# A last layer in another order: half 0's feed-forward moved behind both softmaxes, PSUM banks given out by stage, identity products between the PE's steps

## The chip, the cores and the metric

One core of a Trainium2 chip runs the whole program. The metric is device time in microseconds. The kernel before takes 263.65 us, the median of three runs (263.55 to 263.95). One further execution, under the profiler, took 260.92 us; its instructions span 259.1 us of that.

## The reference

1024 rows of 128 numbers (32 samples of 32 rows) go through four layers in float32: a feed-forward chosen per sample, a rotation, a mixture of experts with two experts per row, and at the end a transformer layer. Only the last one is touched:

```python
x = _ln(src) * (1.0 + scale) + shift
q = (x @ Wq + bq).reshape(B, S, N_HEAD, HEAD_DIM).transpose(0, 2, 1, 3)   # k, v alike
scores = jnp.einsum('bhqd,bhkd->bhqk', q / math.sqrt(HEAD_DIM), k)
scores = scores + attention_bias
scores = jnp.where(src_mask, -jnp.inf, scores.astype(jnp.float32))
probs = jax.nn.softmax(scores, axis=-1).astype(v.dtype)
ctx = jnp.einsum('bhqk,bhkd->bhqd', probs, v)
...
x = x + (ctx @ Wo + bo)
h = _ln(x) * g2 + beta2
ff = _gelu2(h @ W1 + b1) @ W2 + b2
return x + ff
```

## The kernel before

The rows are eight tiles of 128. Half 0 is tiles 0 to 3, half 1 tiles 4 to 7. The experts' layer (30 blocks of 128 rows, 15 for each half) works on half 0 first, so that half 0's queries, keys and values of the last layer are made between half 1's blocks. What follows the last block, the part from about 185 us on, is a pipeline over tiles that four engines share. Each engine has its own program, in a fixed order written out by hand at the end of its function; an engine waits at an instruction until the semaphores it names have been raised, and everything behind it on that engine waits too.

A tile t goes through these steps (names as in the code). Norm of the experts' result: `add_rows` (DVE), `norm3` (POOL), `rows3` (DVE), `n3_turn` (PE transposes), `x3` (DVE, scale and shift). Queries and keys: `query_key` (PE, two products; then ACT writes the keys, one instruction per group of heads), `queries_by_head` (POOL). `values` is one step per half. Softmax: `scores` (PE, four products), the bias and the row maximum (DVE), `subtract` (POOL), `exps` (ACT), `transposed` (DVE). Then `context` (PE, 16 small products), `divide` (DVE), `ctx_turn` (PE), `ctx_out` (ACT), `x4` (PE, two products), `stats4` (DVE), `norm4` (POOL), `rows4` (DVE, two instructions), `n4_turn` (PE), `h4_scale` (ACT), `ffn_up` (PE, four products), `ffn_gelu` (ACT, four Gelus), `ffn_down` (PE, four products), `result` (DVE), and a transfer of 64 KB to the output (SP).

Before the change each tile of half 0 runs to its end while half 1's norm and queries are made. A tile's `x4`, its transposes and its `ffn_down` lie in one PSUM bank, and half 1's scores use the banks of half 0's tiles again: `scores(4)` to `scores(7)` wait for `result(0)` to `result(3)` (`out_ready`). ACT alternates between Gelu, used by `ffn_gelu`, and Exp, used by `exps`; a change of function costs a table load there.

`keep_busy(out, n)` (L1245) issues n products of the identity with itself into a bank that is free. Before the change it is called in layer 0 only.

## Time and profile before

| | us |
|---|---|
| median of 3 runs | 263.65 |
| profiled execution | 260.92 |
| its span, first to last instruction | 259.1 |
| last layer alone, from the first half-0 scores (185.32) to the end | 73.8 |
| PE without work while half 1's scores wait, 222.3 to 230.0 | 7.7 |
| PE at half clock, within 193 to 204 and 227 to 244 | about 27 |

### The profile page before, as it was taken

To read this page: it belongs to the slowest core of one execution; us is meant where nothing else is said; L and a number is where in the kernel's file an instruction comes from. 1 tells how busy PE (TensorE), PEld (TensorE's weight loads), DVE (VectorE), ACT (ScalarE), POOL (GpSimd) and SP (SyncE) were. 2 spreads that over 40 slices of the span, in tenths; PEclk is the share of its full clock that TensorE was granted. 3 is DMA by queue.
4 is the path that set the end of the run, shared out by engine and by line. 5 is a ranking of instruction groups with operands and counts; after the bars stand their busy time and mean duration, and the time that the engine had idled before them with its cause. 6 is when DMAs were issued, how large, how long until landed. Compare 5 with 4: busy or idle time off the path is not lost.

```text
span 259.1 us, 5219 instructions
## 1 busy us (share of the span) xinstructions
PE 194.4 (75%) x1746; PEld 164.6 (64%) x1746; DVE 112.4 (43%) x382; ACT 113.5 (44%) x319; POOL 116.8 (45%) x151
## 2 busy tenths in 40 slices
PE   1699799984999203999999895998746778345775
PEld 1568477654668102999989794997734767233664
DVE  1450655575561450263500329821299845036431
ACT  1356311320302120465556565299722754961533
POOL 4000222243117184079777898999645443311220
PEclk9999999996875755699999999799995799955699
DMA  6999999899002317999779948920120000000001
GB/s 182 210 376 403 404 374 324 295 323 343 8 0 67 136 43 218 390 378 355 266 229 251 377 168 260 342 77 30 41 84 3 0 14 10 10 10 3 1 13 30
DMA packets 29580, 45.64 MB, mean 176 GB/s; under 512 B 3306, under 2 KB 12266, under 8 KB 29298
## 3 DMA queue, kind: packets, MB, share of 16 engines
q1 hardware_dynamic: 26146, 41.30, 46.8%
q0 software_dynamic: 1472, 3.03, 3.2%
q10 hardware_dynamic: 1936, 0.99, 2.4%
q8 instruction: 14, 0.23, 0.3%
q14 instruction: 12, 0.10, 0.1%
HBM read 40.76 MB, written 4.54 MB: 175 GB/s over the span
## 4 chain that ended last, share of the span: by engine, by line
PE 48%; DVE 15%; ACT 13%; POOL 9%; issue 8%; DMA 6%; POOLq 0%; SPq 0%; DVEq 0%; ACTq 0%
PE bank L1242 44%; POOL y_rows L468 3%; ACT hid L651 3%; ACT kx L677 2%; DMA early<-in_early 2%; DVE sc L1118 2%; DMA y_rows<-eo,back_u 1%; PE bank L1311 1%; DVE smax L1122 1%; ACT vb L688 1%; ACT ffn_h L715 1%; POOL xg_rows L456 1%; DVE rows_tm L1090 1%; POOL sums L435 1%; DMA xg<-xg_rows 1%
## 5 line engine op out<-in xcount | busy, mean ns | idle before, releaser
L651 ACT ACTIVATE hid<-bank,b_col 128x128 f32<-128x128 f32 x120 | 34.2, 369 | 26.1 <-PE bank L1242 25.9
L468 POOL DMA_INDIRECT y_rows<-eo,back_u x30 | 29.7, 990 | 19.4 <-ACT eo L660 12.7
L1242 PE MATMUL bank<-l_w,hid 128*128 128x128 f32 x240 | 33.2, 282 | 6.3 <-DVE eo L1084 3.5
L1242 PE MATMUL bank<-xg_t,l_w 128*128 128x128 f32 x240 | 34.5, 292 | 1.4 <-ACT xg_t L640 1.4
L1242 PEld LDWEIGHTS bank<-l_w,hid 128*128 128x128 f32 x240 | 29.8, 195 | 7.7 <-ACT hid L651 3.8
L1242 PEld LDWEIGHTS bank<-xg_t,l_w 128*128 128x128 f32 x240 | 31.4, 205 | 2.3 <-ACT xg_t L640 2.0
L434 POOL TENSOR_SCALAR veps<-stat 128x1 f32<-128x1 f32 x16 | 3.5, 221 | 62.0 <-DVE stat L868 62.0
L1242 PE MATMUL bank<-early 128*128 128x128 f32 x154 | 26.8, 321 | 5.5 <-DMA early<-in_early 5.5
L1242 PEld LDWEIGHTS bank<-early 128*128 128x128 f32 x154 | 23.5, 229 | 11.6 <-issue 6.1
L604 ACT ACTIVATE gel<-bank 128x512 f32<-128x512 f32 x8 | 4.8, 595 | 37.9 <-PE bank L1242 37.9
L456 POOL DMA_INDIRECT xg_rows<-hfx,place_u x16 | 16.1, 1008 | 4.7 <-issue 4.7
L1242 PE MATMUL bank<-kx,qx 128*128 128x128 f32 x64 | 9.1, 298 | 10.1 <-DVE out_tm L1162 10.1
L715 ACT ACTIVATE ffn_h<-bank,early 128x128 f32<-128x128 f32 x32 | 9.2, 368 | 13.7 <-PE bank L1242 13.7
L1242 PEld LDWEIGHTS bank<-kx,qx 128*128 128x128 f32 x64 | 8.3, 209 | 10.7 <-issue 10.7
L525 POOL TENSOR_TENSOR sc<-sc,smax 128x512 f32<-128x512 f32 x8 | 8.4, 1052 | 14.5 <-DVE smax L1122 14.5
L518 POOL TENSOR_TENSOR qx<-q_s,late 128x512 f32<-128x512 f32 x8 | 8.3, 1042 | 9.5 <-issue 8.1
L1404 PE MATMUL bank<-early,xg 128*128 128x128 f32 x30 | 5.6, 316 | 9.0 <-DMA xg<-xg_rows 9.0
L1084 DVE COPY eo<-bank 128x128 f32<-128x128 f32 x15 | 4.3, 289 | 18.1 <-PE bank L1242 18.0
L434 POOL TENSOR_SCALAR veps_l<-stat 128x1 f32<-128x1 f32 x16 | 3.5, 221 | 18.3 <-DVE stat L1146 15.7
L677 ACT ACTIVATE kx<-bank,qkv_bias 32x128 f32<-32x128 f32 x32 | 11.4, 356 | 0.3
L1003 DVE SCALAR_TENSOR_TENSOR back<-xg,spare 128x15 f32<-128x15 f32 x2 | 0.4, 177 | 24.8 <-DMA xg<-xg_rows 24.8
L1242 PE MATMUL bank<-l_w,x_t 128*32 128x512 f32 x64 | 10.8, 753 | 0.0
(214 smaller groups left out, 407.8 us busy)
## 6 DMA issues: line engine op xcount, KB each, us to landing
l_w<-in_w SPq DMA_DIRECT2D x60, 256.0 KB, 3.9
l_w<-in_wi SPq DMA_DIRECT2D x32, 256.0 KB, 5.2
l_w<-in_wo SPq DMA_DIRECT2D x32, 256.0 KB, 5.9
bias<-in_fside SPq DMA_DIRECT2D x1, 2048.0 KB, 10.8
xg<-xg_rows SPq DMA_DIRECT2D x2, 709.5 KB, 6.7
late<-in_late SPq DMA_DIRECT2D x1, 1026.0 KB, 9.1
yk<-y_rows SPq DMA_DIRECT2D x8, 128.0 KB, 2.3
xg_rows<-xg ACTq DMA_DIRECT2D x1, 967.5 KB, 14.8
```

Of the source, the lines that this page charges most:

```text
L434: link(pool.tensor_scalar(shifted[:, 0:n], in_, eps, None, ALU.add))
L456: pool.indirect_dma_start(xg_d[:, :], bass.IndirectOffsetOnAxis(ap=place_u[:, i:i + 1], axis=0), hfx[:, i // 4, i % 4, :], None).then_inc( ...
L468: pool.indirect_dma_start(y_d[hv][:, :], bass.IndirectOffsetOnAxis(ap=back_u[:, hv, k:k + 1], axis=0), eo[:, g % EO, :], None).then_inc(d_ ...
L518: pool.tensor_tensor(qx[:, t % 4, :, :, :], by_sample(q_s[:, t % 4, :]).unsqueeze(2).broadcast_to(shape), lt("head").unsqueeze(1).unsqueez ...
L525: pool.tensor_tensor(a, a, per_sample(smax[:, t, :]), ALU.subtract).then_inc(sub_ready, 1)
L604: act.activation(gel[:, t % 2, :], bank[H_BANK[t % 2]][:, :], ACT.Gelu).then_inc(gel_ready, 1)
L651: act.activation(hid[:, g % HID, w], bank[HID_BANK[g % 2]][:, w], ACT.Relu, bias=b1_col[:, hv, c, k:k + 1]).then_inc(relu_ready, 1)
L677: ins = act.activation(kx[f, t % 4, hg, :], qk[f, at + P:at + 2 * P], ACT.Identity, bias=qkv_bias[f, 1:2])
L715: act.activation(ffn_h[:, t % 2, c, :], bank[F1_BANK[t]][:, c * P:(c + 1) * P], ACT.Gelu_apprx_sigmoid, bias=col("ffn_b1", c)).then_inc(ff ...
L1118: then(dve.tensor_tensor(sc[:, t % 4, :].rearrange("p (b g s) -> p b g s", b=J, g=HG), bank[SCORE_BANK[t]][:, :].rearrange("p (b g s) -> p ...
L1242: return pe.matmul(out, lhsT, rhs, start=start, stop=stop)
L1404: ins = pe.transpose(bank[XG_BANK][:, i * P:(i + 1) * P], xg[:, j * XG + i, 0:D], ident)
```

## The change

The functions of the last layer keep their arithmetic. What changes:

- Half 0's feed-forward moves behind half 1's last `exps`. It is done in groups (`FFN`): tiles 0 to 3 together, then 4 and 5, then 6 and 7. A Gelu now covers 512 or 256 columns; `ffn_up` is one product of 512 columns for a chunk of the hidden layer, or two of 256. Results and transfers go by group: three in place of eight.
- PSUM banks go by stage: scores in 3 and 5 (alternating), `x4` with its transposes in 6 and 7 (alternating), half 1's norm and queries in 2 and 1, context in 0, `ffn_up` in 4 and 1, `ffn_down` in 3 and 5.
- Of the scores' two DVE steps the maximum is now a step of its own (`maxima`).
- The orders of PE, ACT, DVE and POOL are written anew, and 18 calls of `keep_busy(bank[4], 4)`, four identity products each, stand in the PE's.

```diff
+FFN = ((0, 4, 1), (4, 2, 2), (6, 2, 2))
...
-        W_BO_BANK, N3_BANK, QK_BANK, V_BANK = 3, (6, 2), (7, 7, 3, 3, 5, 5, 5, 5), (6, 2)
-        SCORE_BANK, CTX_BANK, F1_BANK = (7, 3, 1, 2, 6, 7, 3, 1), 0, (4, 4, 4, 4, 4, 5, 4, 5)
-        X4_BANK = (6, 7, 3, 1, 2, 6, 7, 3)
-        TURN_COLS, F2_COLS = slice(2 * P, 3 * P), slice(3 * P, 4 * P)
+        W_BO_BANK, N3_BANK, QK_BANK, V_BANK = 3, (6, 6, 6, 6, 2, 1, 2, 1), (7, 7, 3, 3, 2, 1, 2, 1), (6, 2)
+        SCORE_BANK, CTX_BANK, X4_BANK = (3, 5), 0, (6, 7)
+        F1_BANK, F2_BANK = (4, 1), (3, 5, 3)
+        TURN_COLS = slice(2 * P, 3 * P)
...
+            def ffn_gelu(i, piece):
+
+                _, n, chunks = FFN[i]
+                act.wait_ge(f1_done, (0, 4, 6)[i] + piece + 1)
+                if i == 2:
+                    act.wait_ge(f2_done, 1)
+                for k in range(chunks):
+                    c = piece * chunks + k
+                    act.activation(ffn_h[i][:, c, 0:n * P], bank[F1_BANK[piece % 2]][:, k * n * P:(k + 1) * n * P],
+                                   ACT.Gelu_apprx_sigmoid, bias=col("ffn_b1", c)).then_inc(ffn_ready, 1)
...
             def scores(t):
 
-                o = bank[SCORE_BANK[t]]
+                o = bank[SCORE_BANK[t % 2]]
                 pe.wait_ge(qx_ready, t + 1)
-                pe.wait_ge(k_ready, max(t + 1, 2 * t + 2 if t < 2 else 0))
-                if t == 2:
-                    pe.wait_ge(relu_ready, C * NBLK)
-                elif t == 3:
-                    pe.wait_ge(eo1_ready, SLOT_BLOCKS)
-                elif t >= 4:
-                    pe.wait_ge(out_ready, t - 3)
+                pe.wait_ge(k_ready, max(t + 1, 4))
+                if t == 1:
+                    pe.wait_ge(xg_t_ready, 2 * GROUPS)
+                elif t >= 2:
+                    pe.wait_ge(score_read, t - 1)
...
             def ctx_turn(t):
...
-                elif t < 4:
-                    pe.wait_ge(score_read, t)
-                elif t == 4:
-                    pe.wait_ge(v_ready, 2 * H4 * J)
+                elif t == 1:
+                    pe.wait_ge(k_ready, 2)
                 else:
-                    pe.wait_ge(score_read, t)
-                pe.transpose(bank[X4_BANK[t]][:, TURN_COLS], ctx_tm[:, t % 2, :], ident).then_inc(ctx_turned, 1)
+                    pe.wait_ge(h4_ready, t - 1)
+                pe.transpose(bank[X4_BANK[t % 2]][:, TURN_COLS], ctx_tm[:, t % 2, :], ident).then_inc(ctx_turned, 1)
...
+            def ffn_up(i, piece):
+
+                t, n, chunks = FFN[i]
+                pe.wait_ge(h4_ready, t + n)
...
+                for k in range(chunks):
+                    ins = mm(bank[F1_BANK[piece % 2]][:, k * n * P:(k + 1) * n * P], lt("w1", (piece * chunks + k) * P, P),
+                             h_t[:, t * P:(t + n) * P])
                 ins.then_inc(f1_done, 1)
...
             scores(3)
+            pe.wait_ge(eo1_ready, SLOT_BLOCKS)
+            keep_busy(bank[F1_BANK[0]], 4)
             context(0)
+            keep_busy(bank[F1_BANK[0]], 4)
+            n3_turn(4)
+            keep_busy(bank[F1_BANK[0]], 4)
+            query_key(4)
+            n3_turn(5)
...
+            keep_busy(bank[F1_BANK[0]], 4)
+            n4_turn(2)
             n4_turn(3)
-            ffn_down(2)
-            scores(5)
-            query_key(7)
...
+            ffn_up(0, 0)
             x4(4)
+            ctx_turn(5)
             context(6)
-            ctx_turn(5)
+            ffn_up(0, 1)
             x4(5)
+            context(7)
+            ffn_down(0, 0)
...
```

Three places show what this makes of the engines' programs. In the names, `early` is the identity, `ctx_tm`, `ctx_t`, `nrm_tm` and `x3_t` are tiles between the steps, `vb0` and `vb1` the values of half 0 and half 1, `pt` the transposed softmax, `sc` the scores, `kx` and `qx` the keys and queries.

First, PE from half 0's second `context` on. Before:

```order
L1242 MATMUL bank0<-vb0_140,pt_126 32x36 [waits ctx_div,v_ready,pt_ready]
L1242 MATMUL bank0<-vb0_140,pt_126 32x36 x15
L1515 MATMUL bank6<-early_49,ctx_tm_121 128x128 [waits v_ready,ctx_div]
L1242 MATMUL bank6<-late_117,ctx_t_122 128x128 [waits ctx_t_ready]
L1242 MATMUL bank6<-early_49,x3_t_119 128x128
L1242 MATMUL bank0<-vb0_140,pt_126 32x36 [waits ctx_div,v_ready,pt_ready]
L1242 MATMUL bank0<-vb0_140,pt_126 32x36 x15
L1515 MATMUL bank7<-early_49,ctx_tm_121 128x128 [waits score_read,ctx_div]
L1451 MATMUL bank2<-early_49,nrm_tm_53 128x128 [waits n3_ready,score_read]
L1242 MATMUL bank7<-late_117,ctx_t_122 128x128 [waits ctx_t_ready]
L1242 MATMUL bank7<-early_49,x3_t_119 128x128
```

After:

```order
L1259 MATMUL bank4<-early_49 128x128 x4
L1470 MATMUL bank2<-early_49,nrm_tm_53 128x128 [waits n3_ready,eo1_ready]
L1259 MATMUL bank4<-early_49 128x128 x4
L1259 MATMUL bank2<-x3_t_119,w_qk_71 128x128 [waits x3_ready]
L1259 MATMUL bank2<-x3_t_119,w_qk_71 128x128
L1470 MATMUL bank1<-early_49,nrm_tm_53 128x128 [waits n3_ready,relu_ready]
L1259 MATMUL bank4<-early_49 128x128 x4
L1259 MATMUL bank1<-x3_t_119,w_qk_71 128x128 [waits x3_ready]
L1259 MATMUL bank1<-x3_t_119,w_qk_71 128x128
L1470 MATMUL bank2<-early_49,nrm_tm_53 128x128 [waits n3_ready,k_ready]
L1259 MATMUL bank4<-early_49 128x128 x4
```

Half 1's norm (`nrm_tm` turned into banks 2 and 1) and its queries come forward, right behind half 0's first context, with a group of identity products ahead of each step; `x4` and the feed-forward of half 0 no longer stand among them.

Second, PE around half 1's third and fourth scores. Before:

```order
L1242 MATMUL bank3<-kx_139,qx_137 128x128 [waits out_ready,k_ready,qx_ready]
L1242 MATMUL bank3<-kx_139,qx_137 128x128 x3
L1242 MATMUL bank1<-late_117,ffn_h_124 128x128 [waits ffn_ready] x4
L1242 MATMUL bank1<-kx_139,qx_137 128x128 [waits out_ready,k_ready,qx_ready]
L1242 MATMUL bank1<-kx_139,qx_137 128x128 x3
L1242 MATMUL bank0<-vb1_120,pt_126 32x36 [waits ctx_div,v_ready,pt_ready]
L1242 MATMUL bank0<-vb1_120,pt_126 32x36 x15
L1242 MATMUL bank0<-vb1_120,pt_126 32x36 [waits ctx_div,v_ready,pt_ready]
L1242 MATMUL bank0<-vb1_120,pt_126 32x36 x15
L1515 MATMUL bank2<-early_49,ctx_tm_121 128x128 [waits v_ready,ctx_div]
```

After:

```order
L1259 MATMUL bank4<-early_49 128x128 x4
L1259 MATMUL bank7<-late_117,ctx_t_122 128x128 [waits ctx_t_ready]
L1259 MATMUL bank7<-early_49,x3_t_119 128x128
L1259 MATMUL bank3<-kx_137,qx_135 128x128 [waits score_read,k_ready,qx_ready]
L1259 MATMUL bank3<-kx_137,qx_135 128x128 x3
L1259 MATMUL bank4<-early_49 128x128 x4
L1543 MATMUL bank6<-early_49,nrm_tm_53 128x128 [waits x4_kept,n4_ready]
L1259 MATMUL bank5<-kx_137,qx_135 128x128 [waits score_read,k_ready,qx_ready]
L1259 MATMUL bank5<-kx_137,qx_135 128x128 x3
L1259 MATMUL bank4<-early_49 128x128 x4
L1543 MATMUL bank7<-early_49,nrm_tm_53 128x128 [waits x4_kept,n4_ready]
```

The scores no longer wait for results (`out_ready`) but for the bias addition two tiles earlier (`score_read`), and stand among half 0's `x4` and turns.

Third, ACT from half 1's first `exps` on. Before:

```order
L692 ACT_TABLE_LOAD
L692 ACTIVATE sc_125<-sc_125 128x512 [waits sub_ready]
L688 ACTIVATE vb1_120<-bank2 32x4x4x8 [waits v_zeroed,v_done]
L688 ACTIVATE vb1_120<-bank2 32x4x4x8 x3
L692 ACTIVATE sc_125<-sc_125 128x512 [waits sub_ready]
L688 ACTIVATE vb1_120<-bank2 32x4x4x8 [waits v_zeroed,v_done]
L688 ACTIVATE vb1_120<-bank2 32x4x4x8 x3
L692 ACTIVATE sc_125<-sc_125 128x512 [waits sub_ready] x2
L699 ACTIVATE ctx_t_122<-bank2,qkv_bias_69 128x128 [waits x4_done,ctx_turned]
L699 ACTIVATE ctx_t_122<-bank6,qkv_bias_69 128x128 [waits x4_done,ctx_turned]
L706 ACTIVATE h_t_123<-bank2,early_49 128x128 [waits f1_done,n4_done]
L715 ACT_TABLE_LOAD [waits f2_done]
L715 ACTIVATE ffn_h_124<-bank4,early_49 128x128 [waits f1_done]
```

After:

```order
L701 ACTIVATE sc_123<-sc_123 128x512 [waits sub_ready]
L713 ACTIVATE h_t_139<-bank6,early_49 128x128 [waits n4_done]
L713 ACTIVATE h_t_139<-bank7,early_49 128x128 [waits n4_done]
L708 ACTIVATE ctx_t_122<-bank6,qkv_bias_69 128x128 [waits x4_done,ctx_turned]
L708 ACTIVATE ctx_t_122<-bank7,qkv_bias_69 128x128 [waits x4_done,ctx_turned]
L701 ACTIVATE sc_123<-sc_123 128x512 [waits sub_ready] x2
L713 ACTIVATE h_t_139<-bank6,early_49 128x128 [waits n4_done]
L713 ACTIVATE h_t_139<-bank7,early_49 128x128 [waits n4_done]
L708 ACTIVATE ctx_t_122<-bank6,qkv_bias_69 128x128 [waits x4_done,ctx_turned]
L724 ACT_TABLE_LOAD
L724 ACTIVATE ffn_wide_140<-bank4,early_49 128x512 [waits f1_done]
L708 ACTIVATE ctx_t_122<-bank7,qkv_bias_69 128x128 [waits x4_done,ctx_turned]
```

The table load ahead of `exps` is gone; one load is left, ahead of the first Gelu, behind the last `exps`.

## Rows read from the trace of the kernel before

**Rows 1.** The chain of waits in order of time: start us, us, what.
```profile
225.68 1.28 ACT L692
...
256.75 0.29 DVE out_tm L1162
```

**Rows 2.** Windows: us, busy PE, PEld, DVE, ACT, POOL (x), PEclk, DMA share, GB/s.
```profile
222.30:230.00 7.70, 0.05 (x2) 0.05 (x1) 2.17 (x4) 7.28 (x20) 2.14 (x3) 0.84 0.00 0
230.00:244.30 14.30, 10.16 (x157) 8.41 (x157) 7.24 (x21) 4.28 (x9) 3.39 (x6) 0.50 0.02 6
```

**Rows 3.** The same columns for four single microseconds.
```profile
193.00:194.00 1.00, 0.69 (x33) 0.64 (x33) 0.97 (x3) 0.63 (x1) 0.21 (x1) 0.69 0.00 0
195.00:196.00 1.00, 1.00 (x4) 0.80 (x4) 0.97 (x2) 0.31 (x1) 0.65 (x1) 0.50 0.00 0
200.00:201.00 1.00, 0.87 (x34) 0.60 (x33) 0.93 (x5) 0.00 (x0) 0.23 (x1) 0.50 0.00 0
203.00:204.00 1.00, 1.00 (x8) 1.00 (x8) 0.93 (x4) 0.65 (x1) 0.06 (x1) 0.69 0.00 0
```

**Rows 4.** DVE and POOL in order of time: start us, us, instruction.
```profile
187.56 0.69 DVE L1122 TENSOR_REDUCE smax<-sc 128x16 f32<-128x512 f32 x1
...
194.57 1.09 POOL L525 TENSOR_TENSOR sc<-sc,smax 128x512 f32<-128x512 f32 x1 [1.36 <-DVE smax L1122]
194.78 1.02 DVE L1091 SCALAR_TENSOR_TENSOR rows_tm<-yk,gate,rows_tm 128x128 f32<-128x128 f32 x1
...
197.99 0.34 DVE L1090 SCALAR_TENSOR_TENSOR rows_tm<-yk,gate,rows_tm 128x128 f32<-128x128 f32 x1
...
199.08 0.18 DVE L1094 BATCH_NORM_AGGREGATE stat<-stat 128x2 f32<-128x6 f32 x1
```

**Rows 5.** DVE's groups by form, 186 to 260 us: xcount, busy us, mean ns, idle.
```profile
L1129 DVE STREAM_TRANSPOSE pt<-sc 128x512 f32<-128x512 f32 x8 | 5.6, 697 | 8.1 <-ACT sc L692 8.1
L1122 DVE TENSOR_REDUCE smax<-sc 128x16 f32<-128x512 f32 x8 | 5.5, 686 | 0.3
L1118 DVE TENSOR_TENSOR sc<-bank,bias 128x512 f32<-128x512 f32 x8 | 5.4, 673 | 2.4 <-PE bank L1242 2.4
L1152 DVE TENSOR_SCALAR nrm_tm<-bank,stat,rstd 128x128 f32<-128x128 f32 x8 | 3.2, 404 | 2.1 <-POOL rstd L435 2.1
...
L1156 DVE TENSOR_TENSOR out_tm<-bank,late 128x128 f32<-128x128 f32 x8 | 2.2, 280 | 0.0
...
L1111 DVE TENSOR_TENSOR x_t<-x_t,affine 128x128 f32<-128x128 f32 x4 | 1.2, 291 | 0.1
```

**Rows 6.** PE in order of time: queries, up-projection, two turns; an up-projection at half clock.
```profile
213.26 0.61 PE L1242 MATMUL bank<-x_t,w_qk 128*128 128x128 f32 x4
213.70 1.06 PE L1242 MATMUL bank<-h_t,late 128*128 128x128 f32 x8
214.60 0.27 PE L1451 MATMUL bank<-early,nrm_tm 128*128 128x128 f32 x1
214.71 0.27 PE L1528 MATMUL bank<-early,nrm_tm 128*128 128x128 f32 x1
...
242.19 2.08 PE L1242 MATMUL bank<-h_t,late 128*128 128x128 f32 x8
```

**Rows 7.** PE in order of time, identity products of layer 0.
```profile
44.70 1.06 PE L1242 MATMUL bank<-early 128*128 128x128 f32 x8
45.69 0.50 PE L1242 MATMUL bank<-table,onehot 40*128 40x512 f32 x1
```

**Rows 8.** PE in order of time, context products of half 0.
```profile
190.84 0.47 PE L1242 MATMUL bank<-vb,pt 128*32 128x36 f32 x32 [1.78 <-DVE pt L1129]
```

**Rows 9.** ACT's scaling of a tile for the feed-forward, 186 to 260 us.
```profile
L706 ACT ACTIVATE h_t<-bank,early 128x128 f32<-128x128 f32 x8 | 3.7, 464 | 1.6 <-PE bank L1528 1.5
```

**Rows 10.** The page, costliest groups: layer 0's Gelu over 512 columns.
```profile
L604 ACT ACTIVATE gel<-bank 128x512 f32<-128x512 f32 x8 | 4.8, 595 | 37.9 <-PE bank L1242 37.9
```

**Rows 11.** DMA issues from 205 us on: KB each, us to landing.
```profile
out<-out_tm SPq DMA_DIRECT2D x8, 64.0 KB, 1.6
```

More of the change, by code:

```diff
@@ L1527, in n4_turn @@
                 pe.wait_ge(x4_kept, t + 1)
[L1528 to L1533 removed]
+                pe.transpose(bank[X4_BANK[t % 2]][:, TURN_COLS], nrm_tm[:, t, :], ident).then_inc(n4_done, 1)
+            def ffn_up(i, piece):
+                t, n, chunks = FFN[i]
+                pe.wait_ge(h4_ready, t + n)
+                if i == 0 and piece == 0:
@@ L1619, in _ @@
+            query_key(6)
+            n3_turn(7)
+            keep_busy(bank[F1_BANK[0]], 4)
+            scores(4)
+            context(2)
+            keep_busy(bank[F1_BANK[0]], 4)
             x4(0)
-            context(2)
+            values(1)
+            keep_busy(bank[F1_BANK[0]], 4)
             ctx_turn(1)
-            n3_turn(4)
-            x4(1)
-            context(3)
+            query_key(7)
+            keep_busy(bank[F1_BANK[0]], 4)
+            scores(5)
+            context(3)
@@ L1625, in _ @@
+            keep_busy(bank[F1_BANK[0]], 4)
+            x4(1)
+            scores(6)
+            keep_busy(bank[F1_BANK[0]], 4)
+            n4_turn(0)
+            scores(7)
+            keep_busy(bank[F1_BANK[0]], 4)
+            n4_turn(1)
+            keep_busy(bank[F1_BANK[0]], 4)
+            context(4)
             ctx_turn(2)
-            n4_turn(0)
-            query_key(4)
-            ffn_up(0)
+            keep_busy(bank[F1_BANK[0]], 4)
+            ctx_turn(3)
+            keep_busy(bank[F1_BANK[0]], 4)
@@ L1629, in _ @@
             x4(2)
-            n3_turn(5)
-            ctx_turn(3)
-            n4_turn(1)
-            ffn_down(0)
             x4(3)
-            query_key(5)
-            ffn_up(1)
-            n3_turn(6)
+            keep_busy(bank[F1_BANK[0]], 4)
+            context(5)
+            keep_busy(bank[F1_BANK[0]], 4)
             n4_turn(2)
-            scores(4)
-            ffn_down(1)
-            query_key(6)
-            ffn_up(2)
-            n3_turn(7)
-            n4_turn(3)
-            ffn_down(2)
@@ L1646, in _ @@
-            scores(5)
-            query_key(7)
-            values(1)
-            ffn_up(3)
-            scores(6)
-            ffn_down(3)
-            scores(7)
-            context(4)
-            context(5)
+            n4_turn(3)
             ctx_turn(4)
+            ffn_up(0, 0)
             x4(4)
+            ctx_turn(5)
             context(6)
-            ctx_turn(5)
+            ffn_up(0, 1)
             x4(5)
+            context(7)
+            ffn_down(0, 0)
+            ffn_up(0, 2)
@@ L1660, in _ @@
+            ffn_down(0, 1)
+            ffn_up(0, 3)
             n4_turn(4)
-            context(7)
-            ffn_up(4)
+            ffn_down(0, 2)
             ctx_turn(6)
             n4_turn(5)
+            ffn_down(0, 3)
             x4(6)
-            ffn_down(4)
-            ffn_up(5)
             ctx_turn(7)
+            ffn_up(1, 0)
+            x4(7)
+            ffn_up(1, 1)
+            ffn_down(1, 0)
             n4_turn(6)
-            x4(7)
-            ffn_down(5)
-            ffn_up(6)
+            ffn_down(1, 1)
@@ L1673, in _ @@
             n4_turn(7)
-            ffn_down(6)
-            ffn_up(7)
-            ffn_down(7)
+            ffn_up(2, 0)
+            ffn_up(2, 1)
+            ffn_down(2, 0)
+            ffn_down(2, 1)
 def laid_out(i):
```

270 lines of the change are left out of this document (143 added, 127 removed).

## Prediction

> **What bounds the kernel now.** I read the chain of waits from its end, then busy time by stage, then single instructions in order of time. Up to the last expert block (about 185 us) no instruction is changed, so the whole difference lies in the 74 us behind it. The chain ends with the last addition of a result, 256.75 to 257.04 [rows 1]; the span ends 2.06 us later, at 259.1. No engine bounds this part by its work. The reader is to see two holes. From 222.3 to 230.0 PE worked 0.05 us of 7.7, while ACT was busy 7.28 us [rows 2]: ACT wrote keys and values and then loaded a function table, 1.28 us on the chain [rows 1], before it came to half 1's first Exp. PE's next product, the third scores, waited for a result that stood behind that Exp's transpose in DVE's program. The other hole is spread out: PE ran at half clock from 193 to 204 and from 227 on, and in 230 to 244.3 it was busy 10.16 of 14.3 us at 0.50 [rows 2, 3]. So chains of short steps bound the part, and some of these steps are slowed by the clock.
>
> **What the change costs, leg by leg.** I follow the new order with durations of these rows, on the clock of the profiled execution.
>
> *Leg 1, DVE, to the end of `x3(4)`.* The first maximum starts at 187.56 as before [rows 4]. Then DVE has no hole: four maxima and three bias additions (4 x 0.69 + 3 x 0.67), two transposes (1.4) [rows 5], four `add_rows` at 1.27 each (197.99 to 199.26) [rows 4], one `rows3` (about 0.3), and `x3(4)`, two instructions of 0.29 [rows 5], 0.6. I add 0.7 for a stall: beside a `subtract` on POOL one instruction of `add_rows` took 1.02 us, where the one of its kind at 197.99 took 0.34 [rows 4], and `subtract(3)` falls beside `add_rows(4)` again. Sum: 4.8 + 1.4 + 5.1 + 0.3 + 0.6 + 0.7 = 12.9, with starts that don't overlap: 200.4.
>
> PE in this leg has a group of identity products behind each step, but then waits some 4 us for `n3_turn(4)`. I take it that the clock falls there, as it did at 193 [rows 3]; a group of 1 us can't fill that hole.
>
> *Leg 2, PE at half clock, to `n3_turn(6)`.* A step at full clock costs the distance to the next start: two products 0.44 (starts 213.26 to 213.70), four 0.90 (213.70 to 214.60), a turn 0.11 (214.60 to 214.71); at half clock twice that (2.08 for 1.06) [rows 6]. Four identity products before the next thing took 0.99 at full clock [rows 7]. `query_key(4)` 0.9, turn 0.2, group 2.0, `query_key(5)` 0.9: 4.0, to 204.4. PE works without a hole here, and in such work the clock rose before, in the microsecond from 203 [rows 3], so I let it be full from the end of this leg.
>
> *Leg 3, PE at full clock, to the end of the last of the 18 groups.* From `n3_turn(6)` on the operands of nearly every step are there before PE is, because the group ahead of the step takes 0.99 and the other engines' steps 0.3 to 1.8. So PE sums up: the 14 groups that are left (13.9), four `scores` and `values` (5 x 0.90), two `query_key` and four `x4` (6 x 0.44), five `context` at 0.47 [rows 8], eight turns (0.9) = 24.3, to 228.7. The groups are more than half of it. Nothing hides them here, so they are priced in full; without them the handovers between the engines would bound this leg.
>
> *Leg 4, the feed-forwards, to the end.* Ahead of the last group stands `context(5)`, which ends at 227.7. DVE divides (0.5, an estimate from two of its 0.28 instructions) and does `rows4(2)` and `rows4(3)`, 0.40 and 0.28 each [rows 5]: to 229.6. A turn and `h4_scale` (0.46) [rows 9]: 230.2. PE then has seven blocks of four products' columns (`ffn_up` is one product of 512; columns are the same, so 0.90 each), two `x4`, two `context` and turns: 8.4, to 238.6, with Gelu, table load and half 1's norm beside it. Then ACT's Gelu of 512 columns (0.60) [rows 10] and `h4_scale(4)` let PE wait to 239.0; the last `ffn_down` of half 0, four more such blocks, two `x4` and four turns (4.5 + 0.9 + 0.4) give 244.8; `h4_scale(7)` with its handovers 0.7; two `ffn_up` 1.8; two Gelus of 256 columns (at most 0.60 each), the last two chunks of `ffn_down` (0.45 and 0.2 to finish), and the last addition 0.45, with handovers: 249.8.
>
> *Behind it.* 2.06 as before, plus 0.3 for a last transfer of 128 KB, where 64 KB took 1.6 [rows 11]; between nothing and as much again, 1.6, I take the lower part, since the transfer's start is the same. End of the span: 252.1, against 259.1: 7.0 less. I give back 0.5 for handovers in leg 3 that the sum leaves out, and forecast 6.5 less. The profiled execution, 260.92, would become 254.4. The runs' median stands 2.7 above that execution, and I keep this: 263.65 - 6.5 = 257.2 us.
>
> Edits that cost nothing: result and transfer by group (the first two lie under later work), `maxima` apart from `add_bias` (the same two instructions), two table loads less (ACT waits for PE in legs 3 and 4; the 1.28 of rows 1 goes with the hole that leg 3 replaces). The price of a group has two ends: nothing where PE waits longer than it takes, 2.0 us at half clock on the path; I take 0.99, the row of the same instructions.
>
> **A rule weighed.** The 1.02 us of rows 4 is one DVE instruction with two SBUF inputs beside POOL's `subtract`, 194.57 to 195.66; it ended when POOL did. The Trainium skill ("SBUF — State Buffer", section "SBUF: two separate sides") says that the port pair which VectorE and GpSimd share is an exclusive lock, held for a whole instruction, against a VectorE instruction with two SBUF inputs. The trace agrees in this row. By it every such instruction beside POOL's 1 us steps could be stalled like this, and that is the second rival below.
>
> **The rivals.**
>
> *The clock never falls* (leg 2 at full clock). For it: the groups are about as long as the short holes. Against: the 4 us hole of leg 1, and the fall at 193 behind less. Leg 2 would take 2.0 in place of 4.0, but `x3(5)` and `x3(6)` then end last, so 1.6 less: 255.6.
>
> *Stalls between DVE and POOL.* Half 1's `queries_by_head` run on POOL while `x3(5)` to `x3(7)` run on DVE, whose second instruction (L1111) [rows 5] has two SBUF inputs. Three to four stalls of up to 0.7 (1.02 - 0.34) on the path: 2.7 more, 259.9. Against: in leg 3 PE comes later than `x3`, by a group.
>
> *Two banks hold up leg 4.* `ctx_turn(t)` now waits for `h4_scale(t-2)`, since `x4` has banks 6 and 7 alone, so the tiles go through in pairs with some 20 handovers behind one another; at 0.15 each in place of the 0.05 that I used, and one more wait of 1 us for `rows4`: 3.0 more, 260.2. For it: the chain before already shows such waits at its end; against: PE's blocks lie beside most of them.
>
> *The groups hold PE up at half clock: slower.* If the clock doesn't rise by 204.4, each microsecond of leg 3's work costs another. 24.3 less the contexts' 2.4 is 22 us of work that doubles; the gain of 6.5 is gone when 6.5 us of it run at half clock, that is if the rise comes 13 us late, at about 217. If all of it runs so, 279; the middle of what loses, about 268. For it: at 195 PE was fully busy for a microsecond and stayed at 0.50, and the rise came only within 203 to 204 [rows 3]. Against: from leg 2 on PE has no hole at all. The Trainium skill ("TensorE: Matmul & The Clock Gate", section "What's actually happening") calls half clock the default and activity what releases it; by that rule the groups bring the rise, and rows 3 agree.
>
> **How the numbers follow.** Forecast 257.2: 0.45. Clock never falls, 255.6: 0.15. Stalls, 259.9: 0.13. Two banks, 260.2: 0.13. Half clock, slower: 0.14. Within the forecast, legs 1 to 4 have bounds of their own: the stall in leg 1 (0 to 0.7), the group's price (0.89, as four other products, to 0.99: 1.4 over leg 3), the last transfer (0 to 1.6). The range is 254.6 to 261.8: it takes in the forecast, the fast case and both middle ones, and leaves out the slow one and their outer ends. A measurement of this kernel can tell about 0.2% (0.5 us) from no change. Faster by more: 0.83, all cases but the slow one, less 0.03 for their tails. Within: 0.05, from those tails and from a rise that is just late enough. Slower: 0.12.
>
> **What would show it.** In the changed kernel's profile: half 1's last scores end near 220 (230 to 232 before); PE's busy share from 204 to 228 near 1.0 at clock 1.00, with the groups some 14 us of it; no table load between the two halves' Exps; the last addition near 250. Leg 2 is right if the clock is 0.50 between about 197 and 204. I am wrong if groups show 2 us each beyond 207, if DVE, not PE, is without holes in leg 3, or if PE's waits for `h4_scale` and `x4` in the last 20 us sum to more than 5 us.

## The result, and the profile after

| | before | changed |
|---|---|---|
| median of 4 runs each, one chip | 263.60 | 251.62 |
| range of the runs | 261.80 to 263.95 | 250.54 to 254.36 |
| profiled execution | 260.92 | 252.49 |
| its span | 259.1 | 250.7 |
| first maximum to last result in it | 69.48 | 60.22 |

The ratio is 0.9545, with a 95% interval of 0.9471 to 0.9619 (each kernel's runs more than 1.5% above its fastest are left out of the ratio, but not out of the medians, here and below): faster, by 12.0 us where 6.5 were forecast, and below the range. A second comparison, on another chip, gave 0.9773 (0.9664 to 0.9882), a third 0.9607 (0.9559 to 0.9655). The numbers of one program scatter more than the forecast allowed for, and part of the 12.0 is that.

First the profile, cut at the four legs of the prediction. Windows of the changed kernel, columns as in [rows 2]:

```profile
188.23:199.82 11.59, 6.25 (x72) 5.72 (x73) 11.07 (x29) 2.52 (x4) 7.08 (x12) 0.91 0.18 51
199.82:203.10 3.28, 3.00 (x20) 2.80 (x19) 2.15 (x7) 1.71 (x6) 1.68 (x2) 0.80 0.00 0
203.10:226.56 23.46, 23.46 (x344) 22.61 (x344) 14.83 (x42) 13.94 (x41) 10.46 (x15) 1.00 0.01 2
226.56:248.45 21.89, 19.84 (x180) 15.64 (x178) 8.95 (x29) 11.18 (x23) 3.13 (x8) 1.00 0.05 19
```

DVE has almost no hole in leg 1 (11.07 of 11.59), PE none at all in leg 3 (23.46 of 23.46, clock 1.00). Both holes of [rows 2] are gone: where PE had 0.05 us of work in 7.7, and 10.16 in 14.3 at half clock, it now works at full clock. The legs took 11.59, 3.28, 23.46 and 21.89 us; forecast were 12.9, 4.0, 24.3 and 21.1.

The clock around leg 2, in single microseconds, as [rows 3]:

```profile
197.00:198.00 1.00, 0.00 (x0) 0.00 (x0) 0.93 (x4) 0.00 (x0) 0.71 (x3) 0.87 0.00 0
198.00:199.00 1.00, 0.72 (x4) 0.76 (x5) 0.93 (x4) 0.00 (x0) 0.78 (x2) 0.50 0.00 0
201.00:202.00 1.00, 1.00 (x10) 1.00 (x9) 0.53 (x3) 0.66 (x3) 0.18 (x1) 0.92 0.00 0
```

It fell in the microsecond from 197, in PE's hole, and was back within the one from 201, PE having worked without a hole since 198.3. It did not fall again before the last result. Leg 1 and its stalls, DVE and POOL in order of time (columns as [rows 4]):

```profile
188.23 0.69 DVE L1135 TENSOR_REDUCE smax<-sc 128x16 f32<-128x512 f32 x1
...
193.42 1.05 POOL L529 TENSOR_TENSOR sc<-sc,smax 128x512 f32<-128x512 f32 x1 [0.73 <-DVE smax L1135]
193.88 0.73 DVE L1099 SCALAR_TENSOR_TENSOR rows_tm<-yk,gate,rows_tm 128x128 f32<-128x128 f32 x1
...
195.47 0.32 DVE L1099 SCALAR_TENSOR_TENSOR rows_tm<-yk,gate,rows_tm 128x128 f32<-128x128 f32 x1
...
199.53 0.29 DVE L1120 TENSOR_TENSOR x_t<-x_t,affine 128x128 f32<-128x128 f32 x1
```

The stall foreseen beside `subtract(3)` is there, with 0.41 us (0.73 less 0.32) in place of 0.7. Leg 3 and the start of leg 4, PE in order of time (columns as [rows 6]; the identity products are "bank<-early ... x8"):

```profile
208.55 1.16 PE L1259 MATMUL bank<-early 128*128 128x128 f32 x8
209.54 0.39 PE L1259 MATMUL bank<-late,ctx_t 128*128 128x128 f32 x2
...
217.95 1.06 PE L1259 MATMUL bank<-kx,qx 128*128 128x128 f32 x8
218.84 1.06 PE L1259 MATMUL bank<-early 128*128 128x128 f32 x8
219.74 0.27 PE L1543 MATMUL bank<-early,nrm_tm 128*128 128x128 f32 x1
...
225.57 1.16 PE L1259 MATMUL bank<-early 128*128 128x128 f32 x8
226.96 0.30 PE L1543 MATMUL bank<-early,nrm_tm 128*128 128x128 f32 x1 [0.23 <-DVE out_tm L1169]
```

A group takes 0.89 to 0.90 (218.84 to 219.74), and 0.99 only beside a context product, whose shape is another: just ahead of one or, as at 208.55 (to 209.54), just behind one. Half 1's last scores (217.95) end at 219.0, as the prediction asked (near 220); before the change they began only at 229.98. Last, the one table load that is left in this part, in ACT's order of time, and the end, in the chain of waits:

```profile
228.67 1.28 ACT L724 ACT_TABLE_LOAD   x1
```

```profile
243.67 0.47 ACT h_t L713
...
244.18 3.82 PE bank L1259 x24
248.01 0.02 issue
248.03 0.42 DVE out_tm L1176
```

The chain ends as before in the addition of a result, but now hangs on PE's last 24 records and one `h4_scale`. The span ends 2.25 us behind it (2.06 before).

### The profile page after: what moved, and what is told of

Its sections match the earlier page's. It is cut to its first block, busy times and chain, and to the rows that moved or that the text cites. A ratio compares the mean times of both kernels' runs of the same rounds, so it can differ in the third digit from the quotient of the medians.

```text
span 250.7 us, 5386 instructions
## 1 busy us (share of the span) xinstructions
PE 202.2 (81%) x1850; PEld 173.1 (69%) x1850; DVE 114.2 (46%) x377; ACT 108.6 (43%) x297; POOL 117.3 (47%) x151
## 4 chain that ended last, share of the span: by engine, by line
PE 54%; DVE 14%; ACT 9%; POOL 9%; issue 7%; DMA 6%; SPq 0%; DVEq 0%; ACTq 0%; POOLq 0%
PE bank L1259 48%; POOL y_rows L472 3%; ACT hid L660 3%; ACT kx L686 2%; DVE rows_tm L1099 2%; DMA early<-in_early 2%; POOL rstd L439 2%; PE bank L1328 2%; POOL xg_rows L460 1%; DMA xg<-xg_rows 1%; POOL sums L439 1%; DVE sc L1127 1%; DMA y_rows<-eo,back_u 1%; PE bank L1421 1%; DMA yk<-y_rows 1%
## 5 line engine op out<-in xcount | busy, mean ns | idle before, releaser
L1259 PE MATMUL bank<-early 128*128 128x128 f32 x298 | 46.8, 303 | 5.5 <-DMA early<-in_early 5.5
L1259 PEld LDWEIGHTS bank<-early 128*128 128x128 f32 x298 | 42.0, 215 | 11.7 <-issue 6.1
L472 POOL DMA_INDIRECT y_rows<-eo,back_u x30 | 29.7, 991 | 19.6 <-ACT eo L669 12.9
L1421 PEld LDWEIGHTS bank<-early,xg 128*128 128x128 f32 x30 | 4.2, 163 | 9.0 <-DMA xg<-xg_rows 9.0
L495 POOL TENSOR_TENSOR bias<-bias,mask_f 128x512 f32<-128x512 f32 x8 | 10.2, 1278 | 0.2
L697 ACT ACTIVATE vb<-bank 32x128 f32<-32x128 f32 x32 | 8.6, 268 | 3.7 <-PE bank L1259 3.0
```

The costliest lines, as they stand in the source:

```text
L472: pool.indirect_dma_start(y_d[hv][:, :], bass.IndirectOffsetOnAxis(ap=back_u[:, hv, k:k + 1], axis=0), eo[:, g % EO, :], None).then_inc(d_ ...
L495: pool.tensor_tensor(a, a, by_sample(mask_f[:, hv * HALF:(hv + 1) * HALF]), ALU.add).then_inc(bias_ready, 1)
L697: act.activation(out[:, j, :, :, f], ps[S * j:S * (j + 1), :, :, f], ACT.Copy).then_inc(v_ready, 1)
L1259: return pe.matmul(out, lhsT, rhs, start=start, stop=stop)
L1421: ins = pe.transpose(bank[XG_BANK][:, i * P:(i + 1) * P], xg[:, j * XG + i, 0:D], ident)
```

## The experiments

Two theories stood against each other from the start: *order*, that the gain comes from half 0's feed-forward no longer standing between the softmaxes, with the banks that this needs; and *clock*, that it comes from the identity products keeping PE at full clock. A third question was the scatter of whole runs. Each profile is read by three points: the first maximum, the third norm turn (`n3_turn(6)`) and the start of `context(5)`; the stretch ends with the last result. "Hole" is PE's wait for `n3_turn(4)`.

| kernel | to third turn | to context(5) | to last result | stretch | median, us |
|---|---|---|---|---|---|
| before, 4 profiles | | | | 69.48 to 71.23 | 260.7 to 263.6 |
| changed, 4 profiles | 14.83 to 15.38 | 22.0 to 22.1 | 23.2 to 23.3 | 60.18 to 60.67 | 251.6 to 254.1 |
| no groups | 15.67 | 20.03 | 25.86 | 61.56 | 253.28 |
| groups of 1 | 15.65 | 18.13 | 24.94 | 58.72 | 251.47 |
| groups of 2 | 15.66 | 19.00 | 23.16 | 57.82 | 248.86 |
| groups of 8 | 16.38 | 33.62 | 23.34 | 73.34 | 266.08 |
| groups of 4, hole filled | 14.18 | 22.06 | 23.16 | 59.40 | 251.30 |
| groups of 2, hole filled | 14.17 | 17.47 | 23.27 | 54.91 | 247.07 |
| groups of 1, hole filled | 14.18 | 17.25 | 24.69 | 56.12 | 249.29 |
| hole filled, no groups | 14.74 | 18.41 | 25.12 | 58.27 | 250.11 |

The stretch is the finer measure, but in most rows it is that of one profile, and four of one kernel differ by 0.5 us (changed) and 1.75 us (before). The medians also hold the part ahead, which no experiment touches: between these profiles the first maximum starts anywhere from 184.90 to 192.52 us.

**The two kernels again, on one chip.** Unchanged.

> The kernel before once more, five rounds and a profile. Theory A (the missed 3.6 us of the forecast are the anchor: the profiled execution of before happened to be a fast one): other executions of before spread over 260.5 to 264, a new profile lands anywhere in it, and the difference lies ahead of the last layer, so that the stretch from the first maximum of the scores to the last result is again 69.5 +- 0.5 us. Theory B (the last layer itself differs from one execution to the next, for instance by when the clock falls and rises): that stretch differs by more than 1 us from 69.5.

> The changed kernel once more. Theory A: from the first maximum to the last result 60.2 +- 0.5 us again, the median 250.5 to 252.5, and executions differ ahead of the last layer. Theory B: that stretch moves by over 1 us.

Before 261.99 us, ratio to itself 1.0015 (0.9939 to 1.0092); the changed kernel 254.12, ratio 0.9773, above the 250.5 to 252.5 that were expected. The changed kernel's stretch is 60.55, within its bounds. Before's is 71.23, 1.75 longer than in the first profile, so here theory B came true: of the 3.6 us by which this execution is longer, only about half lies ahead of the first maximum (189.45 against 187.56). And one comparison is uncertain by about 1%, five times the 0.2% that the prediction took for it.

**No groups.** All 18 calls are left out:

```diff
-            keep_busy(bank[F1_BANK[0]], 4)
```

> The new order and banks without any of the 18 groups of identity products. If the groups earn their time by the clock (the theory of the change as I priced it has them at 0.9 us each on PE's path, 12.5 us in the third leg): without them the third leg is bound by handovers, about 17 us at full clock, some 20 where PE is at 1.2 GHz, and the fourth leg starts at half clock and loses 2 to 3 us; sum between 2 us faster and 2 us slower than with them. Rival 1, groups only cost: 4 to 6 us faster than with them. Rival 2, the clock is what the whole change lives on: 4 us or more slower than with them, near 256.

253.28 us, 0.9744 (0.9657 to 0.9831), against 254.12 with the groups. Windows between the points of the table:

```profile
188.80:204.47 15.67, 5.62 (x59) 4.55 (x59) 14.07 (x36) 4.21 (x9) 8.68 (x13) 0.72 0.13 38
204.47:224.50 20.03, 16.19 (x202) 13.89 (x201) 14.59 (x34) 13.79 (x41) 8.96 (x12) 0.67 0.01 2
224.50:250.36 25.86, 23.02 (x211) 17.60 (x210) 10.25 (x33) 11.38 (x23) 4.53 (x12) 0.83 0.04 16
```

Order holds: at a clock of 0.67 to 0.83 the stretch still is 61.56, 8.5 less than the mean of before's four (70.06). The groups of four add 1.1 (60.41 is the mean of the changed kernel's four). They cost 2.0 us between the third turn and `context(5)`, and bring back 0.3 to 0.8 ahead of the third turn and 2.6 behind `context(5)`, where the clock is 1.00 in place of 0.83. The medians don't show this 1.1: by them the kernel without groups is 0.8 us the faster, well within what a comparison can tell. *Order* means here the order, the banks and the feed-forward in groups together; no run takes these apart.

**Groups of two, one, eight.** The same calls with 2, 1 or 8, as

```diff
-            keep_busy(bank[F1_BANK[0]], 4)
+            keep_busy(bank[F1_BANK[0]], 2)
```

> The same 18 groups, two identity products in each in place of four. If PE's own work bounds the third leg (no hole from 204 to 226): 14 x 0.45 = 6 us less there, until handovers bind, so 3 to 6 us faster if the clock stays at 2.4 GHz. Rival, the groups are needed for the clock: PE's share falls, it shows 0.50 in the third leg, and the time is the same or up to 3 us more.

> Groups of one identity product in place of four. The price theory (a group costs its products on PE's program, 0.22 us each at full clock, and any group holds the clock): the part from the third norm turn to the last context product, 19.0 us with groups of two, becomes 17.5 to 19.0, and the stretch from the first maximum to the last result 56.5 to 58.0 us. The rival (the clock must be held by enough work, and one product in each wait isn't): the clock is at half through most of the stretch as with no groups, the part behind the last context product is 25 to 26 us in place of 23.2, and the stretch is 60 to 62 us.

> Groups of eight identity products in place of four. If a group stands on PE's program with its full price (0.89 us for four at full clock), the 14 groups between the third norm turn and the last context product add 14 x 0.89 = 12.5 us there, 22.0 becomes 34.5, and the stretch from the first maximum to the last result is about 72 us, no shorter than before's 69.5 to 71.2: the kernel loses what the order gained. The rival (the groups lie in waits of PE): the part grows by less than 3 us, the stretch stays under 63.

Ratios: two 0.9568 (0.9471 to 0.9664), one 0.9576 (0.9428 to 0.9725), eight 1.0269 (1.0200 to 1.0337). The middle windows of two, of one and of eight, and one's last:

```profile
200.57:219.57 19.00, 18.02 (x253) 16.99 (x252) 13.85 (x36) 13.79 (x41) 9.07 (x12) 0.90 0.01 3
```

```profile
204.15:222.28 18.13, 15.98 (x227) 14.75 (x226) 14.60 (x35) 13.78 (x41) 8.80 (x11) 0.87 0.01 2
222.28:247.22 24.94, 21.85 (x213) 17.11 (x212) 10.13 (x33) 11.31 (x24) 4.66 (x12) 0.93 0.05 17
```

```profile
208.90:242.52 33.62, 33.62 (x410) 32.84 (x408) 14.35 (x37) 14.01 (x41) 10.25 (x15) 1.00 0.01 2
```

Eight against four: 33.62 less 22.07 is 11.55 us, with PE full in both. Between these two points PE's program has 13 groups (the 14th stands behind `context(5)`), so these are 13 x 4 products at 0.22 each, or 0.89 a group: the price that the theory took, its 12.5 being for 14 groups. The kernel is slower than before. Two products in a group give 2.6 us of the stretch (5.3 by the medians) where 3 to 6 were expected; the clock did fall with them in the first part and is 0.90 in the middle one. They hold the clock in the last part as well as four (23.16) and cost less; one does not (0.93 there), so one is not simply half of two: its stretch, 58.72, lies between the two expectations and refutes the lower and the upper one.

**The hole filled.** Twenty products in place of a group between `context(0)` and `n3_turn(4)`, with the other groups at 4, 2, 1 (the one ahead of `context(0)` at 2) or left out:

```diff
             context(0)
-            keep_busy(bank[F1_BANK[0]], 4)
+            keep_busy(bank[F1_BANK[0]], 20)
             n3_turn(4)
```

> The changed kernel, its groups of four kept, but 20 products in place of 4 between the first context product of half 1's first group and the first norm turn. If that hole is the only thing that lets the clock fall there, the granted clock stays at 1.00 from the first maximum to the end, the third norm turn comes 14.0 to 14.5 us behind the first maximum in place of 14.9 to 15.4, and the stretch is 59.2 to 60.0 us in place of 60.2 to 60.6. If the hole's end is a handover of DVE alone and the clock doesn't matter, the stretch is 60.2 to 61.0.

> Groups of two identity products in place of four, but 20 products between the first context product of half 1's first group and the first turn of the new norm, where PE waits some 4 us (4 at a time there before). Theory 'the clock falls in that hole': the granted clock stays at 1.00 through it, from the first maximum to the third turn of the norm takes 13.9 to 14.3 us in place of 15.7 with groups of two alone, and the stretch from the first maximum to the last result 56.3 to 57.0 us in place of 57.8. Rival 'the hole is a handover of DVE and the clock has no part in it': the 20 products only fill it (20 x 0.22 = 4.4 us against about 4 of waiting), PE comes up to 0.5 late, and the stretch is 57.8 to 58.4.

> As the kernel with groups of two and 20 products in the hole, but one product in each of the 16 groups behind it. By the price theory 14 groups with one product less give back up to 14 x 0.22 = 3.1 us, but with groups of two PE was already waiting for others in part of this stretch: 54.9 us becomes 53 to 54.5. The rival (one product is too little to hold the clock): it falls behind the scores, as with groups of one alone, where it was at half for some 4 us near the 38th microsecond: 55 to 57.

> The 20 products in the hole and none of the other groups. If the clock needs filling only where PE waits for several microseconds, it stays at 1.00 for most of the stretch and the stretch is 53 to 55 us, the shortest of all. If the short waits let it fall too (as with no products at all, where it was at half for 31 of 61 us), the stretch is 56 to 61, and the groups, not the one filled hole, hold the clock in legs 3 and 4.

Ratios: four 0.9647 (0.9556 to 0.9739), two 0.9404 (0.9266 to 0.9542), none 0.9568 (0.9443 to 0.9694); for one there is no ratio, 249.29 stands against 260.72 of before. Windows of two, then the middle window of four, then the last window of none:

```profile
184.90:199.07 14.17, 10.56 (x110) 9.46 (x110) 13.22 (x34) 4.23 (x10) 8.75 (x13) 1.00 0.14 42
199.07:216.54 17.47, 16.47 (x253) 15.56 (x253) 14.28 (x38) 13.80 (x41) 8.99 (x12) 1.00 0.01 3
216.54:239.81 23.27, 20.78 (x215) 16.52 (x214) 9.93 (x32) 11.18 (x23) 4.47 (x12) 1.00 0.05 18
```

```profile
202.59:224.65 22.06, 22.06 (x305) 21.28 (x305) 14.02 (x38) 13.92 (x41) 9.44 (x13) 1.00 0.01 3
```

```profile
220.52:245.64 25.12, 22.29 (x211) 17.18 (x210) 10.24 (x33) 11.38 (x23) 4.52 (x12) 0.86 0.05 17
```

With four or two the clock is 1.00 from the first maximum to the last result: the hole is what let it fall in leg 1, and the third turn comes 0.7 to 1.5 us sooner. The two kernels then differ only in the groups, at one clock: 22.06 against 17.47 for 13 x 2 products, 0.18 each, since PE waits 1.0 us with two. With two the stretch, 54.91, is below even the 56.3 that its theory asked for: with the clock held, the middle part came down as well, from 19.00 to 17.47. The short waits matter too. With one product in each the stretch is 56.12, as the rival had it, and the last part takes 24.69; without groups the clock falls in spite of the filled hole, the last part takes 25.12, and the stretch, 58.27, is again the rival's. Groups of two with the hole filled are the best version found, 247.07 us against 263.27 for before; the stretch is 5.5 shorter than the changed kernel's, and 6.65 shorter than without any products. In the new order a held clock is thus worth at least 6.65 us, if it is held cheaply.

**Before with its hole filled.** 32 products meant for the hole of [rows 2], put ahead of half 1's third scores:

```diff
+            pe.wait_ge(ctx_div, 4)
+            keep_busy(bank[CTX_BANK], 32)
```

> The kernel before, with 32 identity products into the contexts' bank, ahead of the third scores in PE's program, where PE was busy 0.05 of 7.7 us. Theory 'clock': the hole stays as long (its end is set by ACT and DVE), but PE comes out of it at a granted clock of 1.00, the products behind it take half as long, and the stretch from the first maximum to the last result falls from 69.5 to 71.2 by 3 to 5 us, to 65 to 68. Rival 'the order alone': the stretch behind the hole is a chain of handovers that the clock hardly touches; it falls by less than 1 us, or rises by up to 0.5 where the products end late.

```profile
222.30:230.00 7.70, 7.25 (x65) 7.05 (x64) 1.92 (x3) 7.28 (x20) 1.93 (x2) 1.00 0.01 2
230.00:244.30 14.30, 9.04 (x157) 7.19 (x157) 7.60 (x23) 4.95 (x12) 3.66 (x6) 0.66 0.02 6
```

PE in order of time, of before and then of this kernel:

```profile
220.38 1.06 PE L1242 MATMUL bank<-kx,qx 128*128 128x128 f32 x8
...
229.98 2.04 PE L1242 MATMUL bank<-kx,qx 128*128 128x128 f32 x8 [7.65 <-DVE out_tm L1162]
```

```profile
220.45 7.31 PE L1242 MATMUL bank<-early 128*128 128x128 f32 x64
227.59 1.06 PE L1242 MATMUL bank<-kx,qx 128*128 128x128 f32 x8
...
230.51 1.13 PE L1242 MATMUL bank<-kx,qx 128*128 128x128 f32 x8 [0.97 <-DVE out_tm L1162]
```

The hole of before lies ahead of the fourth scores (229.98), not the third (220.38). The products stand one step too early: they move the third scores to 227.59, and the fourth begin 0.5 later. The time in which PE had been idle is filled at clock 1.00 all the same, and little is gained. Half 1's first Gelu comes 56.12 us behind the first maximum, against 56.75 to 57.12 in the four profiles of before: 0.6 to 1.0 us. PE still has 5.3 us without work in the 14.3 from 230 on, since it waits for the other engines there, and the clock falls once more. It then rises late, as in one profile of before (see *Where the scatter lies*), so that the whole stretch is 70.27; the time is 262.99 us against 263.27, the ratio 1.0142 (1.0061 to 1.0223). So full clock in this one hole isn't worth the 3 to 5 us of its theory. No run held the clock throughout the old order, so what that would be worth there stays open.

**Before without its table loads.** Relu for Gelu in the last feed-forward; this leaves out the Gelu.

```diff
-                    act.activation(ffn_h[:, t % 2, c, :], bank[F1_BANK[t]][:, c * P:(c + 1) * P], ACT.Gelu_apprx_sigmoid,
+                    act.activation(ffn_h[:, t % 2, c, :], bank[F1_BANK[t]][:, c * P:(c + 1) * P], ACT.Relu,
```

> The kernel before, with Relu in place of Gelu in the last layer's feed-forward: it leaves out the Gelu, and with it the loads of function tables between the two halves' Exps; its output is another. It prices what half 0's Gelu between the two softmaxes costs by its tables alone. Theory 'the tables are 1.28 us each on the path once': the stretch from the first maximum to the last result falls by 1.3 to 2.6 us of 69.5 to 71.2. Rival 'the order (half 1's scores behind half 0's feed-forward) is the cost, and the tables a small part of it': it falls by less than 1.3 us, against the 8 us that the new order with the banks gives.

ACT in order of time: the first Exp, where [rows 1] had the load of 1.28 ahead of it, and half 1's first activation of the feed-forward; then the latter in before:

```profile
227.09 0.63 ACT L692 ACTIVATE sc<-sc 128x512 f32<-128x512 f32 x1
...
244.43 1.14 ACT L715 ACTIVATE ffn_h<-bank,early 128x128 f32<-128x128 f32 x4 [2.19 <-PE bank L1242]
```

```profile
244.31 1.15 ACT L715 ACTIVATE ffn_h<-bank,early 128x128 f32<-128x128 f32 x4 [0.89 <-PE bank L1242]
```

The ratio is 0.9985 (0.9885 to 1.0084) and the stretch 70.19, no shorter than before's. But the load on the chain was worth about what it took: the first maximum stands at 188.75 here, so that half 1's first activation comes 55.68 us behind it, against 56.75 (187.56 to 244.31) to 57.12 in the profiles of before, 1.1 to 1.4 sooner. Behind it this execution lost as much again, because its clock rose late (see below). Against the profile of before whose clock rose late too, 71.23, the stretch is 1.0 shorter. Behind each of the other two loads ACT waits for PE (0.52 and 0.89 us). So by this one profile the tables are 1.0 to 1.4 of the 9.65 us, at or below the lower end of their theory's 1.3 to 2.6; the larger part lies in the place of the feed-forward.

**Where the scatter lies.** Both kernels again, unchanged, to see in which part their executions differ.

> The kernel before, unchanged, profiled again, to see where an execution's time above another's lies. Theory 'the part ahead': the instructions ahead of the first maximum, which the change doesn't touch, end anywhere between 184.9 and 192.5 us (as they did in the profiles so far), and the stretch behind it is 69.4 to 71.3 us whatever the total. Rival 'the last layer carries it': the first maximum stands within 1 us of 188 and the stretch differs by what the total does, 67 to 74 us.

> The changed kernel, unchanged, profiled again and timed on this chip beside before. Theory 'the part ahead': a stretch of 60.2 to 60.6 us whatever the total, the first maximum between 184.9 and 192.5; then the medians over enough executions differ by the difference of the stretches, 69.5 to 71.2 against 60.2 to 60.6: 9 to 11 us, and the 12.0 and 7.7 measured so far are scatter about it. Rival 'the size of the gain differs by chip': the stretch differs from 60.2 to 60.6 by a microsecond or more.

> The kernel before once more, as the first of these: the theory wants a stretch of 69.4 to 71.3 us with the first maximum anywhere from 184.9 to 192.5, the rival the first maximum within 1 us of 188 and a stretch of 67 to 74 us.

> The changed kernel once more, for the same question: the theory wants a stretch of 60.2 to 60.6 us and the first maximum anywhere from 184.9 to 192.5, the rival a first maximum within 1 us of 188 and a stretch that takes up the rest of the difference, 58 to 64 us.

First maximum and last result, DVE in order of time, of the first before and the first changed one:

```profile
189.46 0.69 DVE L1122 TENSOR_REDUCE smax<-sc 128x16 f32<-128x512 f32 x1
...
259.02 0.29 DVE L1162 TENSOR_TENSOR out_tm<-out_tm,bank 128x128 f32<-128x128 f32 x1 [2.33 <-PE bank L1242]
```

```profile
187.85 0.69 DVE L1135 TENSOR_REDUCE smax<-sc 128x16 f32<-128x512 f32 x1
...
247.61 0.42 DVE L1176 TENSOR_TENSOR out_tm<-out_tm,bank 128x256 f32<-128x256 f32 x1 [3.98 <-PE bank L1259]
```

The stretches are 69.85 and 69.66 for before, 60.18 and 60.67 for the changed kernel; the first maxima stand at 189.46, 188.19, 187.85 and 189.74. The timed comparison gave 253.15 against 263.19. The stretch stays within 0.1 of where the theory wants it, and the rival, in which the last layer takes up the difference, is out for these executions. It isn't out for the second profile of before, with its 71.23. There, and in the two changed versions of before above, the clock was still at half where it was full in the first profile. Windows from 57 to 61 us behind the first maximum, of the first profile of before, of the second, and of the kernel without table loads:

```profile
244.56:248.56 4.00, 2.75 (x22) 2.37 (x21) 0.88 (x4) 1.76 (x7) 0.79 (x2) 1.00 0.00 0
```

```profile
246.45:250.45 4.00, 2.94 (x14) 2.54 (x13) 0.48 (x2) 1.75 (x6) 0.43 (x2) 0.50 0.00 0
```

```profile
245.75:249.75 4.00, 3.87 (x18) 3.87 (x19) 1.09 (x4) 0.43 (x2) 0.79 (x2) 0.51 0.00 0
```

From half 1's first Gelu to its second it is 3.99 us in the first and 5.40 in the second, 1.4 of the 1.75 between them. So when the clock rises is worth 1.4 us in before's last layer, by itself. The part ahead carries the rest, and its length goes with the clock as well. Of the quickest and the slowest part ahead, up to the first maximum:

```profile
0.00:184.90 184.90, 147.60 (x1238) 123.61 (x1238) 75.85 (x275) 79.15 (x224) 94.85 (x115) 0.91 0.73 240
```

```profile
0.00:192.52 192.52, 154.33 (x1238) 129.09 (x1238) 76.09 (x275) 79.06 (x224) 94.82 (x115) 0.87 0.69 231
```

The instructions are the same, the mean clock is 0.91 against 0.87. No run sets this clock, so that it is the cause is argued and not shown. That the slowest and fastest runs (267.8 and 257.6 for before) differ in the part ahead is an estimate from 192.5 and 184.9, not a profile of them.

## Why the prediction was wrong

**Two steps failed: the anchor, and the sizes of the legs.** The anchor is "The runs' median stands 2.7 above that execution, and I keep this". The changed kernel's median stands 0.9 below its profiled execution (251.62 against 252.49): 3.6 us of the 5.5 between the forecast change and the measured one. The distance belongs to an execution and not to a kernel. Between the two profiled executions the difference is 8.4; the part from the first maximum on gave 9.3, and the first maximum came 0.67 later, in instructions that the change doesn't touch. Over four profiles of each the stretch differs by 9.65 (70.06 less 60.41), and the three comparisons of medians gave 12.0, 7.7 and 10.0. The transfer behind it is 0.2 longer, so some 9.5 us is the change, and the rest of the 12.0 is scatter. What was sound in the step is to difference executions; what was not is to give the answer no more room than the legs needed.

With the anchor as forecast, the profiled execution would have given 255.2, just inside the range. But scatter doesn't excuse the forecast: 6.5 against 9.5 is 3.0 short, 263.65 less 9.5 is 254.1, and the changed kernel's two later medians, 254.12 and 253.15, lie below the range as well. These 3.0 us are the legs (1.8 on the mean of four profiles), the 0.5 given back, 0.6 because the profile of before that the sums started from had the shortest stretch of the four, and 0.1 at the end.

**The legs were 2.0 too long, and the 0.5 given back was not needed.** (2.0 against the profiled execution.) The mechanism in each was as forecast; the sizes were off.

- Leg 1, 1.3 too long. Maxima, additions and transposes took 5.65 where 6.2 were summed (each starts some 0.08 before the last one ends); four `add_rows`, `rows3` and the stall 5.36 where 6.1 were: 1.16 from one `add_rows` to the next, not 1.27 (the sum took a start to an end, 197.99 to 199.26, in a row whose steps overlap), and a stall of 0.41.
- Leg 2, 0.7 too long: the clock rose at 201, where the forecast let it rise at the leg's end. In two of the four profiles it fell sooner and rose later, and the third turn came at 15.38 behind the first maximum, in the others at 14.83 and 14.87. Where it falls and rises is thus itself worth 0.5 us from run to run.
- Leg 3, 0.85 too long, all of it in "the 14 groups that are left (13.9)". Eight took 0.89 and six 0.99: 13.1. [Rows 7] showed a group ahead of a product of another shape, and I took its 0.99 for all, though the lower end, 0.89, was in the text. Everything else in that leg was summed to 10.4, which is what is left of 23.46.
- Leg 4, 0.8 too short: the first turn waits for DVE's `rows4` (the row at 226.96), so that the first `ffn_up` came 0.4 later than summed, and the seven blocks with what goes between them took 9.2 where 8.8 were summed (230.2 to 239.0). The rest, to the last addition, came out within 0.1.

**The rivals.** *The clock never falls* was priced at 1.6 less; filling the hole gives 1.0 less (59.40). *Stalls between DVE and POOL*: one such stall was there, `rows3(7)` with 1.06 us beside `queries_by_head`, but PE was busy meanwhile. *Two banks hold up leg 4*: PE had 2.1 us without work in that leg, so part of the 0.8, and well under the 5 us set as a sign of being wrong. *Groups at half clock* didn't come; but its concern was right in another form. Where PE is full a group is paid for in full, and groups of four are nearly a loss: the order alone gives 8.5 of the 9.65, half the products in each group give 2.6 more, and half of them with the hole filled 5.5 more. The prediction called the groups "more than half" of leg 3, named the handovers as the bound without them, and did not price it.

Two readings in it are off, without weight in the forecast. The product that waited in the hole of before is half 1's fourth scores, not the third (229.98; the third ran at 220.38). And the middle of what loses, between 263.7 and 279, is 271, not 268.

## What to carry to other kernels

Move the work that stands between two chains of short steps first: here that gave most of the gain, with the clock at half for much of the time, and the one table load on the chain gave little more than its own length. Then look at the clock. Filler products are paid for in full where PE is full, and in the old order one filled hole gave 1 us at most, since PE waited for others behind it and the clock fell again. In the new order, where PE is what others wait for, two products in each wait and one filled hole gave 6.65 us more than none, and four in each wait gave 1.1. Forecast the difference of two executions, and give a median of three or four runs the scatter that its program shows ahead of the change.
